# A fused AdaLN / quantised FFN kernel: the last product's staging moves from PSUM to SBUF, some casts move to ScalarE, one conversion is reordered

### What is the reference?

```python
def act_qdq(x):                      # one scale for the whole tensor
    scale = jnp.maximum(jnp.max(jnp.abs(x)) / 32767, 1e-12)
    return jnp.clip(jnp.round(x / scale), -32768, 32767) * scale

x    = act_qdq(x)                                # (4096, 128)
up   = act_qdq(x @ lpbq_dequant(w_up).T)         # (4096, 384)
gate = act_qdq(x @ lpbq_dequant(w_gate).T)
sig  = fixed_qdq_u16(jax.nn.sigmoid(gate))
gate = act_qdq(gate * sig)
o    = act_qdq(gate * up)
return o @ lpbq_dequant(w_down).T                # added to the residual
```

### Which lines change?

The conversion `A11` moves from between `Q10` and `Q11` to ahead of all `Q`, and `A7` one place further back. The rounded blocks are written to a new SBUF tile `Qs` (two buffers of 128 x 3 x 512 int32) in place of PSUM; so the first two no longer wait for the last `O` pieces. Of blocks 3, 5 and 7 the cast from `O_i` to `G` goes to ScalarE. The products use banks 0 to 7, one for each block, and the wait for the addition of block j - 2 is gone; the second half of block 7 goes to bank 0 and waits for the addition of block 0.

```diff
@@ -177,6 +177,7 @@
         U_i = at("U_i", [128, 3, 4096], I16, R1)
         UA = at("UA", [128, 12, 1024], I16, R1 + 16384)
         unread = at("unread", [128, 2, 1024], F32, R1 + 40960)
+        Qs = at("Qs", [128, 2, 3, 512], I32, RH + 49152)
         t_i = at("t_i", [128, 4, 1024], U16, R1 + 98304)
         O_i = at("O_i", [128, 3, 4096], I16, R1 + 49152)
         assert RH == R1 + 106496
@@ -1123,8 +1124,8 @@
         run("""u0 u1 e0 gt gtop e1 u2 gsp u3 r0 e2 gsc q0 e3 r2 s0 t0 q1 u4 r1 r3 y0 u5 e4 m0 s1 t1 u6 e5 q2
                u7 r4 e6 u8 r5 y1 s2 e7 m1 t2 q3 r7 e8 y2 s3 r8 r6 u9 q4 t3 e9 s4 u10 y3 q5 e10 m3 t4 s5 y4 q6
                t5 u11 r9 r10 e11 s6 y5 t6 q7 r11 um q8 s7 t7 ut y6 utop q9 s8 usp m5 t8 usc y7 q10 s9 q11 s10
-               m4 t9 A3 s11a y8 t10 A8 m7 A10 m6 A6 y9 A5 s11b y10 t11a y11a m2 m11a A0 t11b A2 A9 A1 A4 A7
-               m8 m10 m9 y11b m11b""")
+               m4 t9 A3 s11a y8 t10 A8 m7 A10 m6 A6 y9 A5 s11b y10 t11a y11a m2 m11a A0 t11b A2 A9 A1 A4 A11
+               m8 m10 A7 m9 y11b m11b""")
         d_ = dve.do(red(col(MX2), S[:, G2M:G2M + 13], ALU.max), tk["y"])
         p_ = allmax(col(MX2), bank[7], 4, d_)
         d_s2 = dve.do(ts(col(S2), bank[7][:, 128:129], col(SGR), 1e-12, MUL, ALU.max), p_, tk["sgr"])
@@ -1132,7 +1133,7 @@
         d_i2 = dve.do(tt(col(I2), col(I2), col(SGQ), MUL), d_)
         d_i3 = dve.do(tt(col(I3), col(S2), col(SU), MUL), d_s2, tk["iu"])
         d_i3 = dve.do(ts(col(SGR), col(I3), 1.0 / 32767, None, MUL), d_i3)
-        run("""Q0 O0 v0 Q1 Q2 Q3 O1 v1 O2 v2 Q4 O3 v3 O4 v4 Q5 Q6 Q7 O5 v5 O6 v6 O7 v7 Q8 Q9 O8 Q10 A11 Q11 O9 O10
+        run("""Q0 O0 v0 Q1 Q2 Q3 O1 v1 O2 v2 Q4 O3 v3 O4 v4 Q5 Q6 Q7 O5 v5 O6 v6 O7 v7 Q8 Q9 O8 Q10 Q11 O9 O10
                O11 v8 v9 v10 v11""")
 
         wx = (bank[6], WFh[:, 0, :], WFh[:, 0:4, :].rearrange("p k c -> p (k c)"))
@@ -1148,19 +1149,14 @@
         p_o, d_o, l_o = {}, {}, {}
 
         def home(j, t):
-            return bank[0 if (j, t // 2) == (7, 1) else 6 + j % 2]
+            return bank[0 if (j, t // 2) == (7, 1) else j]
 
         d_st, o_p, used = {}, {}, {}
-
-        def part(j, a_, b_):
-            return ps[:, 1536 * (j % 2):1536 * (j % 2) + 1536].bitcast(I32).rearrange("p (q n) -> p q n", q=3)[:, :, 128 * a_:128 * b_]
-
         PARTS = {0: (0, 1, 2, 3, 4), 1: (0, 2, 4)}
 
         def signed(j):
             if j < 8:
-                used[j] = act.do(acp(part(j, 0, 4), G[:, :, 512 * j:512 * j + 512], ACT.Identity, scale=col(I2)), d_i2,
-                                 *(opt(d_st, j - 2) or (o_[10 + j],)))
+                used[j] = act.do(acp(Qs[:, j % 2, :, :], G[:, :, 512 * j:512 * j + 512], ACT.Identity, scale=col(I2)), d_i2, *opt(d_st, j - 2))
 
         signed(0)
 
@@ -1170,9 +1166,12 @@
             parts = PARTS.get(j, (0, 4))
             for a_, b_ in zip(parts, parts[1:]):
                 cs = slice(512 * j + 128 * a_, 512 * j + 128 * b_)
-                d_st[j] = dve.do(stt(O_i[:, :, cs], part(j, a_, b_), col(I3), U_i[:, :, cs], MUL, MUL),
+                d_st[j] = dve.do(stt(O_i[:, :, cs], Qs[:, j % 2, :, 128 * a_:128 * b_], col(I3), U_i[:, :, cs], MUL, MUL),
                                  used[j], d_s, *k_u.values())
-                k_ = pool.do(ts(G[:, :, cs], O_i[:, :, cs], 1.0, 0.0, MUL, ADD), d_st[j])
+                if j in (3, 5, 7):
+                    k_ = act.do(acp(G[:, :, cs], O_i[:, :, cs]), d_st[j])
+                else:
+                    k_ = pool.do(ts(G[:, :, cs], O_i[:, :, cs], 1.0, 0.0, MUL, ADD), d_st[j])
                 for t in range(a_, b_):
                     o_p[j, t] = k_
 
@@ -1181,7 +1180,7 @@
                 c1 = slice(512 * j + 128 * t, 512 * j + 128 * t + 128)
                 for q in range(3):
                     p_o[j, t] = pe.do(mm(home(j, t)[:, 128 * t:128 * t + 128], G[:, q, c1], WFd[:, q, :], q == 0, q == 2),
-                                      o_p[j, t], a_wf[2], *opt(d_o, j - 2), *((d_st[6],) if j == 7 else ()), sig=(q == 2 and t % 2))
+                                      o_p[j, t], a_wf[2], *((d_o[0],) if j == 7 else ()), sig=(q == 2 and t % 2))
 
         def add_o(j):
             w = 2 if j == 7 else 4
```

### What does the profiler show before the change?

One profiled execution on the slowest core, in us unless ns is written; L12 is line 12 of the kernel. 1 busy time (PEld: TensorE's weight loads), 2 busy tenths in 40 slices (PEclk: granted clock), 3 DMA queues, 4 the chain that ended last, 5 costly groups with the idle time before them and its releaser, 6 DMA issues.

```text
span 442.9 us, 8293 instructions
## 1 busy us (share of the span) xinstructions
PE 382.0 (86%) x2497; PEld 331.8 (75%) x2497; DVE 327.0 (74%) x565; ACT 270.9 (61%) x400; POOL 234.6 (53%) x417
## 2 busy tenths in 40 slices
PE   5898987989999999999999999999999983002997
PEld 4675765768999999999999998877867752001697
DVE  3379647856779867767767766645977999989894
ACT  3466577855455445454454454776547799999760
POOL 1367743867768756656657301645529122457252
PEclk9789998999999999999999999999999999555899
DMA  8769970057776776776776710820000000000022
GB/s 265 281 226 338 384 271 0 1 179 258 253 269 225 263 268 228 267 259 229 264 257 228 273 62 26 301 81 0 1 0 0 1 0 0 1 1 0 1 95 96
DMA packets 30440, 68.14 MB, mean 154 GB/s; under 512 B 3487, under 2 KB 18850, under 8 KB 25762
## 3 DMA queue, kind: packets, MB, share of 16 engines
q1 hardware_dynamic: 27770, 63.19, 41.1%
q0 software_dynamic: 1152, 4.19, 2.7%
q10 hardware_dynamic: 1472, 0.20, 0.3%
HBM read 51.98 MB, written 15.60 MB: 153 GB/s over the span
## 4 chain that ended last, share of the span: by engine, by line
PE 60%; DVE 11%; ACT 7%; issue 7%; POOL 7%; DMA 4%; SPq 1%; POOLq 0%; DVEq 0%; ACTq 0%
PE ps L193 43%; PE ps L780 11%; PE ps L783 4%; DVE S L211 3%; PE ps L190 2%; DMA stg<-in_L_cond_skill_up_dram 2%; DMA wscr<-wst 1%; POOL t_i L205 1%; DVE O_i L208 1%; POOL Hl L202 1%; DMA Wr<-wscr 1%; ACT xnT L199 1%; ACT ps L199 1%; POOL XCh L205 1%; DVE G L202 1%
## 5 line engine op out<-in xcount | busy, mean ns | idle before, releaser
L730 POOL CAST xg<-XT 128x64 fp32r x288 | 105.6, 414 | 51.8 <-PE ps L193 43.8
L199 ACT ACTIVATE Gb<-ps 128x512 f32<-128x512 f32 x104 | 62.2, 598 | 89.4 <-PE ps L193 88.3
L202 DVE TENSOR_TENSOR HbS<-Gb,ps 128x512 f32<-128x512 f32 x104 | 71.3, 686 | 56.5 <-PE ps L193 52.8
L193 PE MATMUL ps<-xg,Wr 128*128 128x256 f32 x864 | 111.0, 284 | 2.2 <-DMA Wr<-wscr 1.2
L193 PEld LDWEIGHTS ps<-xg,Wr 128*128 128x128 f32 x864 | 105.5, 190 | 2.7 <-POOL xg L730 1.6
L199 ACT ACTIVATE Hh<-HbS 128x512 fp32r<-128x512 f32 x104 | 65.2, 628 | 12.7 <-DVE HbS L202 12.4
L780 PE MATMUL ps<-WD,Hh 128*128 x288 | 68.6, 328 | 0.0
L783 PE MATMUL ps<-WD,Hl 128*128 x288 | 64.1, 223 | 0.0
L202 DVE TENSOR_TENSOR Hl<-HbS,Hh 128x512 fp32r<-128x512 f32 x86 | 61.2, 716 | 3.0
L783 PEld LDWEIGHTS ps<-WD,Hl 128*128 128x128 f32 x288 | 55.2, 192 | 0.0
L780 PEld LDWEIGHTS ps<-WD,Hh 128*128 128x128 f32 x288 | 54.5, 189 | 0.0
(11 more groups left out here) (186 smaller groups left out, 682.1 us busy)
## 6 DMA issues: line engine op xcount, KB each, us to landing
Wr<-wscr SPq DMA_DIRECT2D x36, 1024.0 KB, 5.1
wscr<-wst SPq DMA_DIRECT2D x16, 512.0 KB, 4.9
yscr<-Yb SPq DMA_DIRECT2D x36, 128.0 KB, 2.7
stg<-n_L_cond_skill_gate_dram SPq DMA_DIRECT2D x8, 256.0 KB, 6.0
stg<-in_L_cond_skill_up_dram SPq DMA_DIRECT2D x8, 256.0 KB, 6.2
wdr<-n_L_cond_skill_down_dram SPq DMA_DIRECT2D x8, 256.0 KB, 6.0
out_dram<-X SPq DMA_DIRECT2D x7, 256.0 KB, 2.1
X<-in_x_dram SPq DMA_DIRECT2D x3, 512.0 KB, 6.9
```

Source lines behind the costliest of these rows:

```text
L193: return lambda e: e.matmul(o_, l, r, start=start, stop=stop, skip_group_check=True)
L199: return lambda e: e.activation(o_, i_, func, **kw)
L202: return lambda e: e.tensor_tensor(o_, a, b, op)
L730: k_xg[i] = pool.do(lambda e, s=s: e.tensor_copy(xg[:, i % XR, :, T * s:T * s + T], XT[:, :, :, bass.ds(regb[i][s], 1)].rearrange("p a t o ...
```

### How fast was the old version?

| | |
|---|---|
| median of three runs | 444.74 us |
| profiled execution, its own time | 444.7 us |
| span of the profiled execution | 442.9 us |
| busy: PE, DVE, ACT, POOL | 382.0, 327.0, 270.9, 234.6 us |
| DVE, two operands of 128x512 f32, both in SBUF (`Hl<-HbS,Hh`) | 716 ns |
| DVE, two operands of 128x512 f32, one in PSUM (`HbS<-Gb,ps`) | 686 ns |
| last scale ready (`DVE S L202`, 415.70 + 0.16) | 415.86 us |
| end of the last product, start of the last addition | 440.10, 440.12 us |

### What was expected?

ScalarE was taken to bound the end of gating and TensorE the last stage; +0.84 us for the delayed Q0 and -0.2 us made about +0.6 us on 444.74 us: 445.3 us, range 444.0 to 446.5.

### What happened to the run time?

The kernel now needs 0.79% more time.

The changed kernel takes 451.13 us (median of 18 runs, 445.35 to 453.78). The kernel before, run beside it, takes 446.34 us (median of 18, 442.63 to 448.88). The ratio is 1.0079, 95% interval 1.0055 to 1.0103: slower by 0.8%, about 3.5 us, where 445.3 us and "within 0.5%" were forecast. The forecast was 0.6 us on top of the 444.74 us of the three runs known then; the 18 runs of the same kernel have their median 1.6 us higher, so that much of the distance to 451.13 us has nothing to do with the change. Both medians come from undisturbed and disturbed runs alike, the ratio from undisturbed ones alone.

What follows compares the result with a forecast made beforehand.

Steps and rivals of the forecast that it cites:

- I expect little from the new source: Last stage, VectorE's pass reading the rounded block from SBUF: 716 ns and 686 ns passes are alike, so little change.
- 0.7 us of starvation: Last stage: TensorE's 192 instructions need 21.8 us from 417.63, leaving at most 0.7 us without data before 440.1.
- VectorE's pass and addition: Last stage: 1.81 us plus 0.75 us a block stays under TensorE's 2.73 us per block.
- The rate of TensorE: Last stage: after one 0.34 us stall, TensorE runs 144 instructions in 16.34 us, 0.1135 us each.
- The order of the conversions: End of gating, ScalarE: A11 takes 1.06 us, 0.22 us fits the gap, 0.84 us delays Q0 and everything behind.
- Casts on ScalarE: Last stage: ScalarE's two operations of 1.54 us in alternate blocks also stay under TensorE's 2.73 us per block.
- the earlier rounding: Last stage: the converted product's earlier start buys nothing, since its first use waits for the last scale at 415.86.
- the removed waits: Last stage: the bank waits taken out were not what TensorE waited for.
- The 0.2 us that the prediction took off for a shorter stall: Last stage: up to 0.3 us of TensorE's 0.34 us stall may go; counted as -0.2 us in the sum.

### Why was the prediction wrong?

**Main cause: a second SBUF operand on VectorE, beside GpSimd's casts.** The change moved the rounded block from PSUM to SBUF. VectorE's pass, which multiplies that block with the quantised up, then read both its tensors from SBUF while GpSimd cast the previous block, which it also reads from SBUF, and each stopped the other. Moving that tile alone, in the kernel before, made the stretch from the reciprocal of the gated product's scale to the end of the span 49.09 us instead of 44.80 us. Moving it back to PSUM in the changed kernel cut the part from the first pass to the end of the last product from 27.45 to 23.72 us, exactly the time before. Of the 4.55 us that the stretch of the changed kernel gained, 3.73 us are this.

**It takes both halves.** With the second operand taken from PSUM, and the tile still in SBUF, the pass took 1806 ns, and with no cast on GpSimd it took 1818 ns; together they took 2058 ns a pass and 2000 ns a cast on average, where 1808 and 1474 ns are undisturbed. A cast that started 0.08 us behind a pass took 3.06 us, so it stood still for nearly all of it. The Trainium skill, "SBUF — State Buffer", section "Who interferes with whom", states this: a VectorE instruction with two SBUF inputs contends with a GpSimd instruction that reads SBUF, the port pair that the two share is an exclusive lock, and the order of issue decides which of them blocks. By that rule the trace agrees: the cast that came second stood still for 1.59 of the pass's last 1.72 us, and passes that came second took 0.46 and 0.48 us longer, somewhat less than the 0.67 and 0.68 us that the cast's record had left. The same section says that PE and ACT never wait on anyone; ScalarE's casts took 1.48 us, those beside a pass too.

**The step that failed: "I expect little from the new source".** The prediction took the pass to stay at 1.81 us because two groups elsewhere in the profile, two operands in SBUF (716 ns) and one in PSUM (686 ns), were alike. They are alike only on average. The trace of the kernel before already shows the clash inside the first group. Its operations by tile (least, median and most, ns), and two single operations from short windows:

```profile
...
L202 DVE TENSOR_TENSOR HbS<-Gb,ps x104: 668/688/690, 74.6 to 322.7; 128x512 f32<-128x512 f32 x104
...
L202 DVE TENSOR_TENSOR Hl<-HbS,Hh x86: 684/692/845, 89.1 to 324.0; 128x512 fp32r<-128x512 f32 x86
...
166.61 0.84 DVE L202 TENSOR_TENSOR Hl<-HbS,Hh 128x512 fp32r<-128x512 f32 x1
...
166.84 0.76 POOL L730 CAST xg<-XT 128x64 fp32r x1
...
```

With one operand in PSUM all 104 operations lie within 668 to 690 ns, 64 of them beside GpSimd's work. With both in SBUF the 15 that met nothing on GpSimd took 684 to 693 ns, and those that met its casts up to 845 ns; the cast of 128x64 that starts inside one takes 0.76 us, where the median of all 288 such casts is 0.295 us. Only 22 of the 86 took more than 730 ns, so the mean hid it. In the last stage each block is cast while the next is passed, and nearly every pass of the first three blocks met a cast. The rounded block lay in PSUM before, so there the last stage had no clash.

**What it cost TensorE.** The prediction had TensorE as the bound of the last stage with 0.7 us of starvation. It held that VectorE's pass and addition, 1.81 + 0.75 us, stay under the 2.73 us that TensorE takes for a block. The rate of TensorE held: the last 144 instructions took 16.34 us in both kernels. But their data came late: pass and addition together took up to 2.37 + 0.74 us, and one cast alone 3.06 us. TensorE's first instruction came 1.57 us after the first pass began, where it had been 1.27 us. The stalls between its instructions grew from 0.34 to 2.91 us, the last of them ahead of the third block, and its first 48 instructions, broken into four pieces, were busy for 6.62 instead of 5.76 us. Together that is the 3.73 us. From the third block on, TensorE itself was the bound again, and slow passes cost nothing more.

**The order of the conversions: right in kind, a little large.** The conversion of |up| put ahead of Q0, the first conversion of the gated product, was forecast to delay it by 0.84 us. Measured are 0.68 us (1.54 instead of 0.86 us after the reciprocal), and 0.70 us with the order alone changed. Seven conversions took 7.40 us, six 6.37 us, so one more is 1.03 us, not 1.06; 0.22 us of it fell into idle time, as the prediction had it, and 0.13 us into an overlap of the last one with Q0, which it had left out.

**Casts on ScalarE, and the earlier rounding: neither moved the end, as forecast.** With the block in PSUM again and ScalarE's three casts kept, the part from the first pass to the last product took the 23.72 us of before; with the block in SBUF, rounded early, and one operand in PSUM it took 23.71 us. Of eight banks the prediction said that the removed waits were not what TensorE waited for; both these kernels have the products in banks 6 and 7 again, and lose nothing by it. Whether eight banks bring anything where nothing clashes was not run. The 0.2 us that the prediction took off for a shorter stall did not come: TensorE's stall ahead of its last 144 instructions was 0.34 and 0.35 us in these kernels, 0.34 us before.

**What stays open.** The stretch accounts for +4.55 us, the ratio for 0.79% of 446.34, which is 3.5 us, and the two profiled spans differ by 7.6 us. The reciprocal that the stretch starts with comes anywhere from 394.88 to 401.15 us in the profiled runs of the seven kernels, and the first product of the expert layer from 94.3 to 100.1 us, ahead of all that was touched; runs of the kernel before alone range over 441.03 to 449.50 us in one session. Whether the early part leans to one side in a given kernel was not settled. So whole times do not separate the causes. The changed kernel has the ratio 1.0079 to the kernel before, the one with the tile back in PSUM 1.0073 (1.0020 to 1.0126), and the one with the tile alone moved 1.0085 (1.0039 to 1.0131). That the tile is the cause rests on the last stage of one profiled execution of each kernel. It repeats closely there: the four kernels whose pass does not have two SBUF operands took 23.71 or 23.72 us from the first pass to the end of the last product. Whether it is the cast's read or its write that clashes, no run here separates.

### What carries over to other kernels?

Before a tile moves from PSUM to SBUF, list for each VectorE instruction that reads it how many of its tensors would then lie in SBUF, and what GpSimd does in the same microseconds. If it becomes two while GpSimd reads SBUF too, price it as one after the other: here 0.46 to 0.76 us for a pass of 1536 columns that came second, and up to 1.59 us for a cast. Such a clash shows as longer operations of both engines, not as waits, so compare durations by shape, one operation at a time (least and most, since the mean of a group can hide it), and cut a noisy kernel's trace at events close to the change.

### What did the runs show of the hardware that was not expected?

- VectorE with two SBUF operands and GpSimd reading SBUF shut each other out: 1.81 us becomes up to 2.37 us in the changed kernel and up to 2.57 us with the tile alone moved, 1.47 us becomes 3.06 us. The one that starts first keeps its time. The blocked time is counted as busy, so GpSimd looked 100% busy for 10.35 us on seven casts that took 4 x 0.51 + 2 x 0.83 + 1.47 = 5.17 us of work before.
- The time from Q0, the first conversion of the gated product, to the last scale varied from 16.54 to 17.55 us, longer the later TensorE's granted clock left 0.50 while the warming instructions ran, products issued only to keep TensorE busy. The clock rose 13.06 to 15.99 us after Q0 began, and the seven profiled kernels stand in the same order by it as by this time. VectorE waited 0.36 us for the transpose behind them in the kernel before, where the clock had risen about 2 us ahead of it, and 1.20 and 1.37 us in the two slowest kernels, where it was still at 0.50 when the transpose was due.
- ScalarE's rounding of a block takes 1567 ns into SBUF and 1543 ns into PSUM, and its cast 1484 ns against GpSimd's 1474 ns.
